# The last reciprocal roots of a transformer block, and the engine that scales the sixth pair

**Trace summary.** One profiled execution on the slowest core, in us unless ns is written; L12 is line 12 of the kernel. 1 busy time (PEld: TensorE's weight loads), 2 busy tenths in 40 slices (PEclk: granted clock), 3 DMA queues, 4 the chain that ended last, 5 costly groups with the idle time before them and its releaser, 6 DMA issues.

```text
span 109.9 us, 2453 instructions
## 1 busy us (share of the span) xinstructions
PE 103.5 (94%) x689; PEld 93.4 (85%) x689; DVE 89.7 (82%) x289; ACT 84.6 (77%) x321; POOL 56.8 (52%) x125
## 2 busy tenths in 40 slices
PE   6889999999999999999999999999999999999950
PEld 6868799999999999999997769999999999988940
DVE  0588997689989899999989989999999993736271
ACT  5533769899999999998989999877676767676540
POOL 4265456675867778544326108782424242424680
PEclk9999999999999999999999999999999999999999
DMA  1899600306733050300000034323535353202053
GB/s 54 244 341 380 246 3 7 88 11 87 271 12 92 1 95 4 70 25 3 6 0 0 0 118 158 98 108 95 191 98 194 101 191 95 96 5 91 15 173 111
DMA packets 10991, 10.93 MB, mean 99 GB/s; under 512 B 1505, under 2 KB 9057, under 8 KB 10977
## 3 DMA queue, kind: packets, MB, share of 16 engines
q1 hardware_dynamic: 10688, 10.50, 31.7%
q10 hardware_dynamic: 288, 0.26, 0.7%
HBM read 7.08 MB, written 3.68 MB: 98 GB/s over the span
## 4 chain that ended last, share of the span: by engine, by line
PE 79%; DVE 7%; POOL 3%; DMA 3%; ACT 3%; issue 1%; SPq 1%; POOLq 0%
PE bank_o L1148 11%; PE bank_p L1203 9%; PE bank_o L1203 7%; PE bank_q L1105 7%; PE bank_k L1124 6%; PE bank_v L1111 6%; PE bank_s L1124 6%; PE bank_p L1137 6%; PE bank_q L1185 5%; PE bank_k L1185 5%; PE bank_v L1185 5%; PE bank_s L1185 4%; DMA x_sb<-in_L_attn_x 3%; POOL rs_y L480 2%; DVE xn L894 2%; PE bank_t L1094 2%
## 5 line engine op out<-in xcount | busy, mean ns | idle before, releaser
L462 POOL TENSOR_TENSOR rstd_all<-var_all,minus_half 128x4 f32<-128x4 f32 (+1 forms) x24 | 22.6, 942 | 7.7 <-ACT square_o L534 3.9
L1148 PE MATMUL bank_o<-cv,pT 128*128 128x129 f32 x128 | 17.9, 282 | 0.0
L1148 PEld LDWEIGHTS bank_o<-cv,pT 128*128 128x128 f32 x128 | 15.5, 191 | 0.7 <-ACT pT L572 0.7
L545 ACT ACTIVATE square_x<-x_sb,neg_mean 128x128 f32<-128x128 f32 x32 | 12.6, 402 | 0.5 <-DVE x_sb L852 0.5
L1203 PEld LDWEIGHTS bank_o<-wdT,hid 128*128 128x128 f32 x96 | 11.8, 192 | 0.6
L572 ACT ACTIVATE pT<-bank_p 128x512 f32<-128x512 f32 x16 | 9.6, 597 | 3.1 <-PE bank_p L1137 3.0
L1203 PE MATMUL bank_o<-wdT,hid 128*128 128x128 f32 x96 | 11.8, 275 | 0.0
L483 POOL TENSOR_TENSOR y_out<-y_out,x_sb 128x256 f32<-128x256 f32 x6 | 4.4, 729 | 13.8 <-ACT y_out L615 13.8
L1203 PEld LDWEIGHTS bank_p<-wdT,hid 128*128 128x128 f32 x84 | 10.5, 191 | 0.6
L923 DVE SCALAR_TENSOR_TENSOR hid<-silu_g,bank_s 128x512 f32<-128x512 f32 x12 | 8.1, 678 | 3.3 <-ACT silu_g L624 3.2
L923 DVE SCALAR_TENSOR_TENSOR hid<-silu_g,bank_k 128x512 f32<-128x512 f32 x12 | 8.2, 684 | 3.1 <-ACT silu_g L624 3.1
(11 more groups left out here) (131 smaller groups left out, 277.4 us busy)
## 6 DMA issues: line engine op xcount, KB each, us to landing
x_sb<-in_L_attn_x SPq DMA_DIRECT2D x3, 512.0 KB, 6.5
xn_rows<-xn_blocks SPq DMA_DIRECT2D x6, 256.0 KB, 2.0
xn2T_all<-xn_rows SPq DMA_DIRECT2D x6, 256.0 KB, 2.7
out_x<-y_out SPq DMA_DIRECT2D x6, 256.0 KB, 2.1
rstd_bc<-rstd_rows SPq DMA_DIRECT2D x5, 256.0 KB, 3.8
xT_sb<-in_L_attn_xT SPq DMA_DIRECT2D x2, 512.0 KB, 6.6
wguT_int<-in_L_ffn_w_gate_upT SPq DMA_DIRECT2D x1, 384.0 KB, 7.8
out_x<-y_out SPq DMA_DIRECT2D x3, 128.0 KB, 2.0
```

The source lines that it names most:

```text
L462: nc.gpsimd.tensor_tensor(rstd, var, minus_half[:, 0:var.shape[1]], ALU.pow).then_inc(rstd_ready, 1)
L545: last = nc.scalar.activation(square_x[:, u, j:j + 1], x1_sb[:, t, :], ACT.Square, bias=neg_mean[:, t], accum_out=ssq_x[:, u, j:j + 1])
L1148: last = nc.tensor.matmul(bank_o[u][:, j * (D + 1):(j + 1) * (D + 1)], pT[:, u, t, j * P:(j + 1) * P], cv[:, u, t, 1:D + 2], start=(t == 0 ...
```

**Old kernel.**

| what | value |
|---|---|
| time, median of 3 runs | 111.88 us (111.85 to 112.11) |
| profiled execution: its time, its span | 111.74 us, 109.9 us |
| TensorE matmul busy | 103.5 us, 94% of the span |
| VectorE busy | 89.7 us, 82% |
| ScalarE busy | 84.6 us, 77% |
| GpSimd busy | 56.8 us, 52% |
| chain that ended last | TensorE 79%, VectorE 7%, GpSimd 3%, DMA 3%, ScalarE 3% |
| granted TensorE clock | 0.9 or more in all 40 slices |

**Computes.**

```python
x = x + _layernorm(attn(_layernorm(x)))
x = x + _layernorm(ffn(_layernorm(x)))

def _layernorm(x, axis=-1, eps=1e-05):
    m = jnp.mean(x, axis=axis, keepdims=True)
    v = jnp.var(x, axis=axis, keepdims=True)
    return (x - m) / jnp.sqrt(v + eps)

def ffn(x):
    gate = jnp.einsum('bsd,hd->bsh', x, wg)   # 128 -> 384
    up = jnp.einsum('bsd,hd->bsh', x, wu)
    h = jax.nn.silu(gate) * up
    return jnp.einsum('bsh,dh->bsd', h, wd)   # 384 -> 128
```

**Modification.** In pair 7, the half and the last single tile get the reciprocal root from a ScalarE `Sqrt` (with epsilon as its bias) and a VectorE `reciprocal`; the single tile between them keeps GpSimd's power, and GpSimd now adds its epsilon too. ScalarE runs a small `Sqrt` after its last `Silu`. Pair 5's four output tiles are all done by VectorE: its ScalarE scaling and GpSimd addition are gone, and so is TensorE's wait for that scaling.

```diff
         def added_tiles(m):
-            return range(J, FK) if m < NM - 2 else range(0)
+            return range(J, FK) if m < NM - 3 else range(0)
...
# GpSimd, step_b
                 for n, half in enumerate(halves(m)):
                     at = slice(half[0], half[-1] + 1)
-                    if not (isinstance(m, int) and m == NM - 1):
-                        pool.wait_ge(ms_y_ready, parts_before(m) + n + 1)
-                        nc.gpsimd.tensor_tensor(ve_y[:, u, at], ms_y[:, u, at], eps_col[:, at], ALU.add).then_inc(ve_y_done, 1)
-                    pool.wait_ge(ve_y_done, parts_before(m) + n + 1)
+                    if m == NM - 1 and n != 1:
+                        continue
+                    pool.wait_ge(ms_y_ready, parts_before(m) + n + 1)
+                    nc.gpsimd.tensor_tensor(ve_y[:, u, at], ms_y[:, u, at], eps_col[:, at], ALU.add).then_inc(ve_y_done, 1)
+                    pool.wait_ge(ve_y_done, parts_before(m) + (0 if m == NM - 1 else n) + 1)
                     nc.gpsimd.tensor_tensor(rs_y[:, u, at], ve_y[:, u, at], minus_half[:, at], ALU.pow).then_inc(rs_y_ready, 1)
...
# ScalarE
+            def last_deviation(n, part, u):
+                at = slice(part[0], part[-1] + 1)
+                act.wait_ge(ms_y_ready, parts_before(NM - 1) + n + 1)
+                nc.scalar.activation(sd_y[:, at], ms_y[:, u, at], ACT.Sqrt, bias=eps_col[:, 0:1]).then_inc(sd_y_ready, 1)
...
             def y_mean_squares(m, u, parts=None):
...
                     last.then_inc(ms_y_ready, 1)
+                    if m == NM - 1 and n != 1:
+                        last_deviation(n, half, u)
...
             def step_b(m, u):
...
                 silu_chunk(m, 2, (u * HC + 2) % 2)
+                if m == NM - 1:
+                    nc.scalar.activation(table_load[:, 0:1], eps_col[:, 0:1], ACT.Sqrt)
                 scale_y(m - 2, u)
...
# VectorE
-            def last_variances(m, u, parts):
-                for n, half in enumerate(halves(m)):
-                    if n not in parts:
-                        continue
-                    dve.wait_ge(ms_y_ready, parts_before(m) + n + 1)
-                    if n == 0:
-                        dve.wait_ge(ve_y_done, parts_before(m))
-                    nc.vector.tensor_scalar(ve_y[:, u, half[0]:half[-1] + 1], ms_y[:, u, half[0]:half[-1] + 1], EPS, None,
-                                            ALU.add).then_inc(ve_y_done, 1)
+            def last_reciprocal(n, part, u):
+                at = slice(part[0], part[-1] + 1)
+                dve.wait_ge(sd_y_ready, 1 + n // 2)
+                nc.vector.reciprocal(rs_y[:, u, at], sd_y[:, at]).then_inc(rs_last_ready, 1)

             def residual2(m, u):
...
-                if m == NM - 1:
-                    last_variances(m, u, (1, 2))
-                for n, half in enumerate(halves(m)):
-                    dve.wait_ge(rs_y_ready, parts_before(m) + n + 1)
+                parts = halves(m)
+                for n, half in enumerate(parts):
+                    if m == NM - 1 and n == 0:
+                        last_reciprocal(0, half, u)
+                        dve.wait_ge(rs_last_ready, 1)
+                    elif m == NM - 1 and n == 1:
+                        last_reciprocal(2, parts[2], u)
+                        dve.wait_ge(rs_y_ready, parts_before(m) + 1)
+                    elif m == NM - 1:
+                        dve.wait_ge(rs_last_ready, 2)
+                    else:
+                        dve.wait_ge(rs_y_ready, parts_before(m) + n + 1)
...
-                        if m == NM - 2 and k == FK - 2:
-                            last_variances(NM - 1, 1 - u, (0,))
...
# TensorE, down
-                    if 2 <= m < NM:
+                    if 2 <= m < NM and added_tiles(m - 2):
                         pe.wait_ge(y_scaled, m - 1)
```

More of the change, by code:

```diff
@@ L130, in sandwich_block @@
         rs_y = sb("rs_y", [P, 2, FK])
+        sd_y = sb("sd_y", [P, FK])
         y_out = sb("y_out", [P, 3, FK, D])
@@ L227, in sandwich_block @@
         y_done = sem("y_done")
+        sd_y_ready = sem("sd_y_ready")
+        rs_last_ready = sem("rs_last_ready")
         out_stored = [sem(f"out_stored{n}") for n in range(3)]
```

**Effect.** The kernel needs nearly the same time, 0.29% less.

| | before | after |
|---|---|---|
| time, median of 20 runs each | 111.93 us | 111.63 us |
| ratio to before, 95% interval | | 0.9971 (0.9961 to 0.9982) |
| span of the profiled execution | 109.9 us | 109.7 us |
| last matmul ends (its row's start and duration, added) | 105.87 us | 105.77 us |
| VectorE's last write ends | 107.66 us | 107.22 us |

The kernel is 0.29% faster, 0.30 us. The two traces begin their last stage 0.10 us apart (the last `Silu` starts at 101.38 us, before at 101.48), so the row to read is the last one: from TensorE's end to VectorE's last write 0.34 us went away. The store behind that write is not part of it.

A forecast was written before the change was run, and what follows sets the result against it. The prediction took GpSimd's row of powers to bound the end: 106.28 + 0.20 + 0.15 = 106.63, then residuals and handovers to 107.35 to 107.45. Thus 111.88 - 0.26 = 111.62 us, range 111.30 to 111.90 us (8 in 10).

The forecast's parts named there:

- GpSimd set the end: Kernel's end: GpSimd's three back-to-back powers, 1.73 us from 105.55, delay the last tile's residual to 107.31, ending at 107.66.
- pair 5's move to VectorE: Sixth pair's two further tiles fit VectorE's wait; 0.64 us scaling and 0.72 us GpSimd addition go, making room for the load.
- The terms of the sum: Last tile: 106.28 + 0.20 root + 0.15 reciprocal gives 106.63; residuals 0.60 us and handovers lead to 107.35 to 107.45.
- The last tile's root on ScalarE: Last tile, replacing GpSimd's power: a ScalarE root of 0.20 us, taken from a small ScalarE row.
- The reciprocal: Last tile, behind the root: a VectorE reciprocal of some 0.15 us, taken from a small VectorE row.
- GpSimd's one remaining power: Third tile: the power left on GpSimd takes 0.55 us, ends at about 106.7 and fits.
- The handovers: Behind the last tile's reciprocal: about 0.05 us each, besides 0.60 us for the last two tiles' residuals.
- VectorE's queue: Kernel's end: three pairs of residuals and two reciprocals from about 105.25, 2.1 us, again 107.35 or a little more.
- The table load: In the scaling's place at 101.95: 1.28 us plus 0.20 us instruction; later squares some 0.3 us late, GpSimd makes up.
- The forecast's slower case: ScalarE reloads tables before the last square and last root, 2 x 1.28 us, about 114.2 us; slower was given 0.11.
- the store behind it is the same: After the last residual: the store is unchanged, so the end's 0.26 us gain carries over fully, 111.88 to 111.62 us.

**Why the prediction was right, and where it missed.**

**The main cause.** The time fell by 0.30 us because two of GpSimd's three powers behind each other went off the path from the last squares to the last write. Before, GpSimd was busy with them without a pause for 1.73 us, to 107.28, though the last sum was there at 106.28; after, that path runs over a root, a reciprocal and two writes, and VectorE's last write ends 1.45 us behind the last matmul instead of 1.79 us. 111.62 us was forecast and 111.63 us measured, ratio 0.9971 (0.9961 to 0.9982). That the two times agree to 0.01 us is in part luck: the forecast took 0.26 us off 111.88 us, and the kernel before measured 111.93 us in its twenty runs.

**GpSimd set the end, as was forecast, but by little.** VectorE's own queue stood right behind it. Before, VectorE waited for the last tile's sum at 106.31 to add its epsilon, and only then wrote the tiles of the first half and the third tile:

```profile
106.39 0.61 DVE L952 SCALAR_TENSOR_TENSOR y_out<-bank_o,rs_y,x_sb 128x128 f32<-128x128 f32 x2
106.92 0.34 DVE L952 SCALAR_TENSOR_TENSOR y_out<-bank_q,rs_y,x_sb 128x128 f32<-128x128 f32 x1
```

The last write started at 107.31. In the changed kernel it starts 0.26 us after the third tile's, which would have been 107.18 here; so by this estimate the last power alone held it for 0.13 us. The rest of the 0.34 us came because the first half's writes now start 0.03 us behind the last matmul's end instead of 0.52: their power, over at about 106.25 before, and the epsilon ahead of them are both gone. With the same two powers gone but pair 5 as before and the table load behind its scaling, these writes started 0.55 us behind, and the last write ended 1.73 us behind, hardly earlier than before. No run took only the epsilon off VectorE, so this division of the 0.34 us is worked out from rows and not measured.

**The two parts of the change only work together.** The prediction put pair 5's move to VectorE down as what pays for the new table load. The runs bear it out. With only pair 5's two further tiles moved to VectorE the kernel took 111.88 us (ratio 1.0001): the three powers remain. With only the roots changed, pair 5 as before and the table load ahead of its scaling, it took 113.35 us (1.0127): TensorE stood 1.05 us waiting for that scaling. With the load put behind the scaling it was 111.90 us (1.0001): the power of pair 6's second half came so late that VectorE began its last three pairs of writes 0.17 us before the last matmul's end, where in the changed kernel it does so 0.68 us before. Nothing plus nothing is 0.3% here, because each part takes away what the other would wait for.

**The terms of the sum.** The last tile's root on ScalarE was put at 0.20 us and took 0.29: the row it was read from was a small ScalarE instruction without an operand for its bias, and this one has one. That this operand is the reason is what the Trainium skill gives (ScalarE: Activation LUTs, "What ACT_TABLE_LOAD costs"): each pointer operand of one element per partition adds about 93 ns. The two `Sqrt` forms of this trace agree: 0.20 us without a bias column, 0.29 and 0.30 us with it. The reciprocal was put at 0.15 and took 0.17. GpSimd's one remaining power was to be over in time, and was, by 0.04 us (106.58, the write that needs it starts at 106.62). The handovers were put too long, and that evened it out: from the end of the last square's sum to the end of the last write 1.12 us were forecast (106.28 to about 107.40), and 1.05 were measured (106.17 to 107.22); the third tile's write starts at 106.62, while the row of the reciprocal ahead of it still lasts to 106.71.

**VectorE's queue** in the changed kernel was forecast to give the same end as the path over ScalarE. It was close, but did not bind: VectorE paused from 106.41 to 106.54 for the last tile's root.

**The table load** was forecast to make the squares of pair 6's second half (the prediction's "seventh pair") some 0.3 us late, and GpSimd to make up for it. Measured from each trace's last matmul they start 0.26 us later (103.39 against 105.77, before 103.23 against 105.87), and GpSimd's power for them still 0.11 us earlier (104.36, before 104.57).

**The forecast's slower case**, a second table load for the squares, did not come: one load of 1.28 us at 101.99, and squares and roots after it in turn without another.

**The step that missed** is the store: "the store behind it is the same". In the traced execution SyncE took 1.05 us to issue the store of pair 7's first half, 0.56 us before the change, so the third tile's store started at 107.53, behind ScalarE's store of the last tile (107.25); before, ScalarE's at 107.70 was the last. The two stores of the kernel before:

```profile
107.03 0.56 SPq L378 DMA_DIRECT2D out_x<-y_out  x1
...
107.70 0.35 ACTq L692 DMA_DIRECT2D out_x<-y_out  x1
```

The start of the last store thus moved by only 0.17 us where the last write moved by 0.44; measured from the last matmul's end, by 0.07 us and 0.34 us. In six of the seven traces (of the two kernels and the five variants) the span ends 2.1 to 2.3 us behind the start of the last store, so in these executions a delay of that store counts. The 0.30 us between the medians is therefore not read off the ends of these two traces; it rests on the runs in which one part of the change alone gained nothing. Whether the slow issue costs time in most executions is open: with that store issued by ScalarE the ratio was 0.9953 (0.9936 to 0.9970), lower than 0.9971, but the intervals overlap, and in its trace the span ended about 2.6 us behind the last store's start.

**What is open on the main cause** is the share of each power. With only the first half's power put back on GpSimd, the last write in the trace ended 1.80 us behind the last matmul, as late as before, but the median was 111.80 us, ratio 0.9984 (0.9971 to 0.9998): anything from the whole gain to almost none of it fits that interval.

**What to carry to other kernels.**

Look, at the kernel's end, for an engine that does small dependent steps in a row while their inputs are already there, and spread those steps over engines that are idle then; price the table load a new function brings by what stands behind it on that engine, and clear that first. An engine at the head of the chain of waits need not hold the end: when its work is removed, ask what it would wait for next.

**What the runs showed of the hardware.**

- One and the same kind of store, 128 KB from SyncE, took from 0.36 to 1.05 us to issue as the half of the last pair: 0.56 before, 1.05 after, 0.36 with pair 5's part alone, 1.04 and 0.54 in the two kernels with the root alone, 0.95 with the half's power back on GpSimd. Issued by ScalarE it took 0.35 us, and the two stores behind it 0.80 and 0.54 instead of 0.43 and 0.35. No run tells why; the store that SyncE issued before it took 0.34 us in all of them.
- The table load stood in the changed kernel's trace as 1.28 us with no gap on either side: the `Silu` before it ended at 101.98, the load began at 101.99, and the `Sqrt` behind it at 103.28. The Trainium skill's ScalarE: Activation LUTs ("What ACT_TABLE_LOAD costs") gives 1283 ns for the load, which agrees, and about 1380 ns of drain beside it for a switch to another set; this trace shows no such time, and the measurement decides.
- GpSimd's power took 1.02 us for four columns, 0.70 for two and 0.55 for one: by these three some 0.15 us a column and 0.4 us whatever their number, an estimate. So a pair split into two, one and one columns, 1.73 us in a row, keeps GpSimd longer than four at once.
